# Three of six query transfers of each self batch issued by ScalarE instead of SyncE

**Profile.** The page is one execution under the profiler, slowest core; times in us unless marked ns, Lnnn a source line. Parts: engine busy times, 40 slices in busy tenths (PEclk is TensorE's granted clock), DMA queues, the critical chain, the costliest instruction groups (busy, mean ns, idle before and its releaser), DMA issues. The chain is left out here.

```text
span 2318.0 us, 32723 instructions
## 1 busy us (share of the span) xinstructions
PE 2120.5 (91%) x10359; PEld 1191.0 (51%) x10359; DVE 1287.9 (56%) x3377; ACT 1126.8 (49%) x2079; POOL 739.1 (32%) x982
## 2 busy tenths in 40 slices
PE   6897899994999999999999999999859999999995
PEld 2474466661333333333334334334338888888884
DVE  5556543312777777777676777777863542112125
ACT  2223311111698888888866666656622222222223
POOL 3210233334112121222234434345223334333342
PEclk9998999996899999999999999999969999999997
DMA  5335444336443332323245344354127666666784
GB/s 179 130 106 193 137 112 111 93 66 111 89 73 71 66 55 49 75 55 39 30 56 65 42 52 55 49 65 53 23 60 209 192 188 185 186 188 204 201 273 125
DMA packets 200375, 249.75 MB, mean 108 GB/s; under 512 B 29664, under 2 KB 178400, under 8 KB 198176
## 3 DMA queue, kind: packets, MB, share of 16 engines
q1 hardware_dynamic: 178624, 217.96, 38.1%
q0 software_dynamic: 20736, 29.15, 7.2%
q10 hardware_dynamic: 864, 0.79, 0.3%
HBM read 162.77 MB, written 46.53 MB: 90 GB/s over the span
## 5 line engine op out<-in xcount | busy, mean ns | idle before, releaser
L2400 ACT ACTIVATE att_prob<-att_ps 128x512 f32<-128x512 f32 x1024 | 585.5, 596 | 251.2 <-PE att_ps L2240 178.1
L2584 DVE CUSTOM_DVE_ANT_0 att_junk<-att_pm,bias 128x512 bf16<-128x512 f32 x512 | 335.2, 685 | 158.7 <-PE att_pm L2223 157.0
L2580 DVE TENSOR_REDUCE att_tops<-att_pm 128x1 f32<-128x512 f32 x512 | 336.1, 682 | 122.9 <-PE att_pm L2223 121.7
L1529 POOL DMA_INDIRECT sum<-exL_ys,exL_put x106 | 177.2, 1672 | 396.4 <-DVE exL_ys L1731 224.5
L2258 PE MATMUL att_po<-att_prob,att_vals 128*32 128x512 f32 x2048 | 274.5, 608 | 1.0 <-ACT att_prob L2400 1.0
L2223 PE MATMUL att_pm<-att_kstack,head_qstack 96*128 96x512 bf16 x512 | 203.7, 400 | 19.4 <-DMA head_qstack<-att_q 16.8
L2240 PE MATMUL att_ps<-att_qstack,att_kstack 99*128 99x512 bf16 x512 | 194.3, 382 | 16.0 <-ACT att_prob L2400 6.2
L2240 PE MATMUL att_ps<-head_qstack,att_kstack 99*128 99x512 bf16 x512 | 196.4, 384 | 8.3 <-ACT att_prob L2400 3.3
L2223 PE MATMUL att_pm<-att_kstack,att_qstack 96*128 96x512 bf16 x512 | 195.5, 382 | 8.0 <-DMA att_qstack<-att_q 5.0
L2425 POOL TENSOR_SCALAR att_neg<-att_tops 128x16 bf16<-128x16 f32 x62 | 16.0, 258 | 542.7 <-DVE att_tops L2584 334.2
L1622 ACT ACTIVATE exL_hid<-exL_ph,head_b 128x256 f32<-128x256 f32 (+1 forms) x160 | 73.1, 457 | 196.0 <-PE exL_ph L1580 195.2
(11 more groups left out here) (433 smaller groups left out, 3406.1 us busy)
## 6 DMA issues: line engine op xcount, KB each, us to landing
head_qstack<-in_L_W SPq DMA_DIRECT2D x40, 1024.0 KB, 5.3
exL_w<-in_L_W SPq DMA_DIRECT2D x38, 1024.0 KB, 5.3
early_w<-in_L_W SPq DMA_DIRECT2D x16, 1024.0 KB, 5.4
att_qstack<-att_q SPq DMA_DIRECT2D x96, 128.0 KB, 5.3
att_kstack<-att_k SPq DMA_DIRECT2D x96, 128.0 KB, 4.5
head_qstack<-att_q SPq DMA_DIRECT2D x90, 128.0 KB, 5.8
att_kstack<-kstack SPq DMA_DIRECT2D x32, 256.0 KB, 4.8
kstack<-early_k SPq DMA_DIRECT2D x24, 256.0 KB, 4.4
```

The lines of the kernel that those rows point to most:

```text
L1529: pool.indirect_dma_start(out=sums[0], out_offset=bass.IndirectOffsetOnAxis(ap=put[slot][:, c:c + 1], axis=0), in_=ys[slot][:, c, :], in_o ...
L2400: act.activation(prob[i % PROBS][:], ps[i % 2][:], ACT.Exp, scale=SCALE).then_inc(s["p_ready"], 1)
L2580: ins = dve.tensor_reduce(tops[g % 2][:, j, t:t + 1], pm[i % TOPS][:], AX.X, ALU.max)
L2584: ins = dve.tensor_tensor_reduce(junk[:, i % TOPS, :], pm[i % TOPS][:], G["bias"][0][:, t, :], 1.0, -BIG / 2, ALU.add, ALU.max, tops[g % 2 ...
```

**Old kernel.**

- median of 3 runs: 2318.39 us (2315.61 to 2322.12)
- profiled execution: its own time: 2319.74 us
- its span in the profile: 2318.0 us
- PE busy: 2120.5 us, 91%
- DVE busy: 1287.9 us, 56%
- ACT busy: 1126.8 us, 49%
- POOL busy: 739.1 us, 32%

**Reference program.**

```python
def _attention(x, Wq, bq, Wk, bk, Wv, bv, Wo, bo):      # x: 8 x 512 x 256, H = 16, dh = 16
    q = (x @ Wq + bq).reshape(b, s, H, dh)
    k = (x @ Wk + bk).reshape(b, s, H, dh)
    v = (x @ Wv + bv).reshape(b, s, H, dh)
    scores = jnp.einsum('bqhd,bkhd->bhqk', q, k) / math.sqrt(dh)
    attn = jax.nn.softmax(scores, axis=-1)
    out = jnp.einsum('bhqk,bkhd->bqhd', attn, v).reshape(b, s, d)
    return out @ Wo + bo
```

**Patch.** In a self batch that has a successor, SyncE issues the first three of the six transfers of the queries' first half (`o` = 0). ScalarE issues the other three, one each behind the exponentials of steps 26, 27 and 28, after a wait for the cut that the transfers read. The transfers, their size and what waits for them are the same; the key parts, the second half, and the batch from cross to self keep SyncE.

```diff
         LOADS, QUEUED = 12, 3
+        QUEUE_STEPS = (26, 27, 28)
...
+        def by_scalar(w, o):
+
+            return o == 0 and w.me is not None and w.me.self_ and not w.last
...
-                        for k, part in enumerate(terms[0:QUEUED] if w.start else terms):
+                        for k, part in enumerate(terms[0:QUEUED] if w.start or n == "q" and by_scalar(w, o)
+                                                else terms):
                             sp.dma_start(stack[n][par][16 * k:16 * k + 16, o * HC:(o + 1) * HC, :],
                                          parts[n][part][:, o, :]).then_inc(s[f"stacked{o}"], 16)
...
                             act.activation(prob[i % PROBS][:], ps[i % 2][:], ACT.Exp, scale=SCALE).then_inc(s["p_ready"], 1)
+                            if by_scalar(w, 0) and i in QUEUE_STEPS:
+                                k = QUEUED + QUEUE_STEPS.index(i)
+                                act.wait_ge(s["cut0"], past(cuts_before(w.next) + 2))
+                                act.dma_start(stack["q"][1 - par][16 * k:16 * k + 16, 0:HC, :],
+                                              parts["q"][Q_TERMS[k]][:, 0, :]).then_inc(s["stacked0"], 16)
```

**Outcome.** Change in run time: +0.21%.

| | kernel before | with the change |
|---|---|---|
| median | 2321.62 us, 16 runs | 2326.28 us, 16 runs |
| ratio | | 1.0021, 95% interval 1.0013 to 1.0030 |
| span of the profiled execution | 2318.0 us | 2325.4 us |

The change makes the kernel slower by 4.7 us. The forecast was 2321 us, 2.6 us up on the first median of 2318.39; no change beyond 0.3% was the likeliest case, and the measured 0.21% lies in it.

A forecast was written before the change was run, and what follows sets the result against it. TensorE was taken to set the pace where the change acts, stopping for the query stack (8.9 us in all). 2318.4 us plus 2.8 us for later landings, nothing for the rest, gave about 2321 us, range 2314 to 2329.

The forecast's parts named there:

- no change beyond 0.3%: Whole kernel: the time stays within 0.3% of the kernel before; chance 0.67.
- The issues are not what ends last: Query stack wait: SyncE's issues end at 1306.84, TensorE goes on at 1314.07, 7.2 us after the last issue ended.
- The last transfer lands late because ScalarE issues it later, 0.4 us a batch: Query stack: last issue 3.3 us later than SyncE's, landing in 5 us; 0.4 us a batch, 2.8 us over seven.
- doesn't take bytes away: Full DMA engines, about 1301 to 1313: 1.57 MB need about 13 us at 120 GB/s, whatever the queue.
- ScalarE is delayed by 1.9 us a batch: Exponentials of steps 26 to 28: the issues delay ScalarE by 1.9 us a batch, next to idle time.
- What leaks through is nothing: Beyond ScalarE's delay next to its idle time: what reaches the kernel's time was put at nothing.
- The negated maxima are queued sooner, which frees nothing: SyncE's queue: the second negatives go sooner, gaining nothing while TensorE waits for the query stack anyhow.
- The way to faster, two queues sharing the engines better: Query stack: last three transfers land 1 us sooner a batch, 7 us less, 2311 us; faster by over 0.3%: chance 0.06.

The follow-up runs named there:

- the two kernels with early issues: Changed kernel with ScalarE's three issues back to back behind step 25's exponential: 2327.65 us; the same with normalisations at steps 40 to 43: 2325.01 us.

**Why the forecast held, and which of its reasons did not.**

**The main cause.** The kernel lost 4.7 us by two things of about equal size: a longer stall for the query stack, and what that stall set off in VectorE. The stall at step 32 grew by 0.1 to 0.6 us in each of seven batches, 2.7 us in the trace. That pushed VectorE's four normalisations of `yn` under GpSimd's products, where one takes up to 1.39 us instead of 0.40, and added 3.3 us. With the normalisations moved from steps 36 to 39 to steps 40 to 43, behind GpSimd's cuts, the changed kernel took 2321.28 us, 1.0001 of the kernel before, and the median normalisation 404 ns instead of 847, with the stall nearly as long as it was (11.1 us in seven batches against 11.6). With the same shift the kernel before took 2319.42 us. So 1.9 us remain for the stall, and about 3 us of the 4.7 come by way of the normalisations; the intervals of these ratios are about 0.1% wide on either side, and the split is firmer in the traces than in the times.

**The issues are not what ends last.** Right. In the kernel before, 7.2 us passed between SyncE's last issue and TensorE's return, and the DMA engines were full for some 11 of the 15 us from the first key issue to that return. Taking three issues away from SyncE won nothing in any run.

**The last transfer lands late because ScalarE issues it later, 0.4 us a batch.** The size held (0.38 us), by luck: the last issue came 2.4 us later and not 3.3, its transfer took 5.6 us to land and not 5, and the moment of the issue did not set the time. Issued with little else under way it landed in 3.2 us, so the issue had 2.4 us to spare. With ScalarE's issues moved to about the moments at which SyncE had made them, the waits grew from 11.6 to 13.2 us instead of falling to 9, and the kernel took 2327.65 us. With the issues two steps later the waits were 13.5 us (2329.75 us), where that room is used up. What the trace shows in place of the late issue is an uneven end: in the changed kernel the rate with full engines was that of one queue (124 GB/s against 123, from 8.7 to 12.7 us after the first key issue of one batch), 1.56 of 1.60 MB had been moved after the same 13.2 us, and the last 0.04 MB took four slices of 0.39 us instead of two. With the early issues the rate fell as well, to 114 GB/s over the same 4 us. This was the step that failed: the forecast took it that another queue "doesn't take bytes away" and stopped there, without asking whether the same bytes drain and end as fast from two.

**ScalarE is delayed by 1.9 us a batch.** Wrong, and harmless. In the changed kernel's trace the first issue begins at 1306.22, with the exponential that it stands behind, and both run side by side; one exponential a batch started 0.14 us later, and the next one on time.

**What leaks through is nothing.** This term of the sum was the mis-sized one: 3.3 us in the trace, about 3 in the times, not through ScalarE but through VectorE. It could have been asked from the trace of before: there the normalisations took anything from 0.40 to 1.39 us, and the two batches with the longest stall (1.44 and 1.45 us) had already lost 0.9 us behind it.

**The negated maxima are queued sooner, which frees nothing.** SyncE's load of the negated row maxima freed nothing, but it went ahead of ScalarE's three transfers (issued at 1304.48 instead of 1306.89). Its 12 KB are worth 0.1 us at 120 GB/s as an estimate, which the forecast didn't count. No run shows its share.

**The way to faster, two queues sharing the engines better.** The opposite was measured: 11.6 us of waits, and 13.2 with the early issues, against 8.9.

The Trainium skill has the collision in "SBUF — State Buffer", section "Who interferes with whom": VectorE and GpSimd share a port pair as an exclusive lock, `tensor_scalar` can take it, and "Issue order, not op shape, decides who blocks." The trace agrees: 1.36 us where GpSimd's product holds the normalisation, 0.40 where it doesn't. By the recorded starts a normalisation 0.15 us ahead of a product went first, and the product took 1.27 us instead of 1.16, while one only 0.05 us ahead was the one held.

The Trainium skill says in "DMA: Bandwidth & Descriptors", section "Issuing engines are not separate DMA queues", that transfers of several engines interleave on the same 16 DMA engines and that only issue time is saved. The traces agree that the bytes came no sooner; with the early issues they came later too, at 114 GB/s instead of 123 in one batch.

What stays open: why the end is uneven with two queues, and why the early issues drain more slowly. The packets are the same in number and size (1,780 in the same batch of either kernel). In the two kernels with early issues TensorE came back 15.68 to 15.88 us after the first key issue in the ten batches where the load of the negated maxima was issued ahead of ScalarE's last issue, and 14.84 to 15.18 in the four where it was not, against 14.62 to 15.19 with one queue. So the place of that load, or the order in which the issues meet, is an open rival to the number of queues. No run took these apart.

**What to carry to other kernels.**

Before an issue is moved to another engine, look at what fills the time between the last issue and the landing; where the DMA engines are full, a second queue has nothing to win and, as here, can lose. Where VectorE and GpSimd both work in SBUF, look at the min, median and max of VectorE's instruction, not at its mean: here a spread of three to one in one like form was a collision, and a shift of 0.3 us elsewhere turned it on. Such work was better placed behind the other engine's than between its pieces.

**What the runs showed of the hardware that was not expected.**

- An issue of ScalarE runs beside its exponential: 0.56 us from 1306.22, and an exponential of 0.60 us from 1306.22.
- Two queues with work at the same time moved 124 GB/s in the changed kernel and 114 with the early issues, one queue 123, each over the same 4 us of one batch, of the same transfers of 128 KB in packets of up to 2 KB. The last 0.04 MB of the changed kernel took four slices of 0.39 us instead of two.
- Which of VectorE and GpSimd is held turns on less than 0.1 us. In the seven traces a normalisation started up to 0.4 us ahead of a product in 40 cases. Up to 82 ns ahead it was held in all 8 of them (1.33 to 1.39 us); from 149 ns ahead it went first in all 9 (0.40 to 0.42 us); at 83 to 86 ns it was held in 17 and went first in 6, and then the product took 1.33 us instead of 1.16.
- After stalls of 1.9 to 2.2 us for the query stack TensorE's granted clock fell from 1.00 to 0.50 (2.4 to 1.2 GHz) for some 3 us in five batches of the kernels with ScalarE's issues early or late, and stayed at 1.00 in twelve others after stalls as long; each fall cost about 1.5 to 1.6 us. The kernels with all these stalls at 1.8 us or less showed none.
